# Wq folded into the keys of a cross-attention, with the order of a software pipeline changed around it

**Profile.** The page is one execution under the profiler, slowest core; times in us unless marked ns, Lnnn a source line. Parts: engine busy times, 40 slices in busy tenths (PEclk is TensorE's granted clock), DMA queues, the critical chain, the costliest instruction groups (busy, mean ns, idle before and its releaser), DMA issues. The chain is left out here.

```text
span 2632.7 us, 51215 instructions
## 1 busy us (share of the span) xinstructions
PE 2504.6 (95%) x18661; PEld 1594.6 (61%) x18722; DVE 2175.0 (83%) x4011; ACT 1808.6 (69%) x2864; POOL 1070.3 (41%) x1242
## 2 busy tenths in 40 slices
PE   7999999999999999999999999869999999999974
PEld 4555566566566566566566656557767677676742
DVE  7999688888889888888889978527888888888876
ACT  7887587587587687587678657415777677777753
POOL 1223233243332232333333323214766757666763
PEclk9999999999999999999999999989999999999997
DMA  6553343332343343253253243050000000000000
GB/s 189 182 180 108 137 148 132 121 142 99 123 142 116 130 148 129 92 178 131 100 184 145 82 142 114 21 220 13 22 21 22 22 21 22 25 18 25 13 13 16
DMA packets 98970, 255.84 MB, mean 97 GB/s; under 512 B 10400, under 2 KB 40224, under 8 KB 89376
## 3 DMA queue, kind: packets, MB, share of 16 engines
q1 hardware_dynamic: 98720, 252.54, 28.1%
HBM read 214.23 MB, written 38.27 MB: 96 GB/s over the span
## 5 line engine op out<-in xcount | busy, mean ns | idle before, releaser
L986 DVE SCALAR_TENSOR_TENSOR m_xbc<-m_raw,m_cw,m_xbc 128x512 f32<-128x512 f32 x960 | 810.6, 844 | 144.3 <-ACT m_xbc L755 122.9
L212 PE MATMUL m_pj<-m_xs,m_wp 128*128 128x512 f16 x1536 | 584.5, 381 | 5.2 <-ACT m_zb L765 4.0
L213 PE MATMUL m_pj<-m_xs,m_wp 128*128 128x512 f16 x1536 | 583.8, 380 | 0.0
L214 PE MATMUL m_pj<-m_xs,m_wp 128*128 128x512 f16 x1536 | 583.5, 380 | 0.0
L415 POOL COPY m_tails<-m_raw 128x3 f32<-128x3 f32 x320 | 92.1, 288 | 755.2 <-ACT m_xbc L755 754.9
L754 ACT ACTIVATE m_raw<-m_pj 128x512 f32<-128x512 f32 x320 | 188.8, 590 | 188.7 <-PE m_pj L214 188.3
L214 PEld LDWEIGHTS m_pj<-m_xs,m_wp 128*128 128x128 f16 x1536 | 150.7, 98 | 182.5 <-issue 2.2
L212 PEld LDWEIGHTS m_pj<-m_xs,m_wp 128*128 128x128 f16 x1536 | 153.8, 100 | 165.7 <-issue 9.2
L760 ACT ACTIVATE m_xbc<-m_xbc 128x512 f32<-128x512 f32 x320 | 201.0, 628 | 74.8 <-DVE m_xbc L986 73.7
L755 ACT ACTIVATE m_xbc<-m_pj,m_cb,m_cw 128x512 f32<-128x512 f32 x320 | 246.7, 771 | 0.0
L213 PEld LDWEIGHTS m_pj<-m_xs,m_wp 128*128 128x128 f16 x1536 | 150.6, 98 | 152.7 <-issue 1.4
(11 more groups left out here) (243 smaller groups left out, 5866.2 us busy)
## 6 DMA issues: line engine op xcount, KB each, us to landing
m_wp<-parts SPq DMA_DIRECT2D x56, 1536.0 KB, 8.5
m_cumB<-cums SPq DMA_DIRECT2D x64, 512.0 KB, 3.7
m_ecB<-ecums SPq DMA_DIRECT2D x128, 128.0 KB, 3.0
parts<-m_wp SPq DMA_DIRECT2D x8, 1536.0 KB, 7.9
m_xin<-in_x SPq DMA_DIRECT2D x8, 1024.0 KB, 11.1
m_xr<-in_x SPq DMA_DIRECT2D x8, 1024.0 KB, 7.2
x<-m_xr SPq DMA_DIRECT2D x32, 256.0 KB, 2.0
late<-in_w1T SPq DMA_DIRECT2D x16, 512.0 KB, 5.3
```

The costliest lines, as they stand in the source:

```text
L212: eng.matmul(out, ahi(k), bhi(k), start=(k == 0), stop=False)
L213: eng.matmul(out, ahi(k), blo(k), start=False, stop=False)
L214: mm = eng.matmul(out, alo(k), bhi(k), start=False, stop=(k == n - 1))
L986: dve.scalar_tensor_tensor(out=acc, in0=raw[t % 2][:, k:k + T], scalar=cw[:, ch:ch + 1, k], in1=acc, op0=ALU.mult, op1=ALU.add).then_inc(S ...
```

**Timings so far.**

| what | value |
|---|---|
| median of three runs | 2635.8 us |
| profiled execution, its time / its span | 2634.43 us / 2632.7 us |
| granted TensorE clock, mean of the span | 0.981 |
| busy: TensorE, VectorE, ScalarE, GpSimd | 2504.6, 2175.0, 1808.6, 1070.3 us |
| one turn of the second phase (GpSimd L1542 at 2200.89, then 2225.94) | 25.05 us |
| first maximum of a turn on VectorE (L1770) starts | 2199.57 |
| VectorE waits for xhi before L1790 in that turn | 0.46 us |
| the eight f32 score products of a chunk (L1592, at 1755.17) | 2.34 us |
| query product: distance between two of its 96 matmuls (L1439 at 2207.01, L1440 at 2207.06) | about 0.055 us |
| exponential of a chunk (L1701) | 1.24 us |
| gain and bias of a chunk's 2048 columns on GpSimd (L1542, L1544) | 4.55 us each |

**Reference program.**

```python
def xattn(q, kv, Wq, Wk, Wv, Wo, bo):
    qh = (q @ Wq).reshape(B, N, 16, 64).transpose(0, 2, 1, 3)
    kh, vh = (heads of kv @ Wk, kv @ Wv)
    scores = jnp.einsum('bhnd,bhmd->bhnm', qh, kh) * 64 ** -0.5
    out = jnp.einsum('bhnm,bhmd->bhnd', softmax(scores), vh)
    return out.transpose(0, 2, 1, 3).reshape(B, N, 1024) @ Wo + bo

def ffn(x, ...):
    h = bitlinear(layernorm(x, ln1_g, ln1_b), w1, b1)      # 512 -> 2048, 8-bit rows, ternary weights
    h = layernorm(gelu(h), ln2_g, ln2_b)
    return bitlinear(h, w2, b2)                            # 2048 -> 512
x = _layernorm(x + xattn(x, ctx, ...)); x = _layernorm(x + ffn(x, ...))
```

**Change tried.** The first phase no longer cuts Wq; it loads Wq whole into a buffer shared by both phases, and issues the loads of the first two weight pieces at the head of step 8, ahead of the stores of that step. The second phase turns Wq, multiplies it into the keys of each batch (`fold`), keeps the result in two f16 parts (`kf`), and takes the scores straight from the input's two parts. The order of the steps within a turn is changed on TensorE, ScalarE and VectorE. In the last turns two chunks' gain and bias run on VectorE. Several tiles move or share storage.

```diff
-ABS, SPLIT, ROUND = ..., (KD * DI + KI * DM) // 512, ...
+ABS, SPLIT, ROUND = ..., KI * DM // 512, ...
@@ mixer, SyncE
             for it in range(N):
                 blk, j = it // PAIRS, it % PAIRS
+                s = it - FIRST
+                if s == 0:
+                    sp.wait_ge(S["lo_cut"], PAIRS * FILLS + 2 * KD)
+                    load_part(0)
+                    load_part(1)
...
-                s = it - FIRST
-                if s == 0: ...                      # the same, behind the stores
...
+            sp.wait_ge(S["pj_full"], (N - 1) * FILLS)
+            sp.dma_start(wq[:, 0:KD - 1, :], raw_q[:, 0:KD - 1, :]).then_inc(S["wq_in"], 16)
+            sp.wait_ge(S["pj_full"], N * FILLS)
+            sp.dma_start(wq[:, KD - 1:KD, :], raw_q[:, KD - 1:KD, :]).then_inc(S["wq_in"], 16)
@@ attention_ffn
+        def on_vector(age, cc):
+            return age is None and cc >= 3
@@ TensorE, turn
-                if live(1, age, cc):
-                    for j in range(PAIRS):
-                        mm = pe.matmul(bank[j // PER_BANK][:, o:o + PW], qT[:, j, :], KB[:, b, j, :], start=True, stop=True)
+                    if m == 0:
+                        turn_wq()                   # 32 transposes
+                        for k in range(KD - 1):
+                            fold(0, k)
+                    if m == 1:
+                        fold(1, 0)
+                if live(2, age, cc): turn_p(0)      # wait p_done
                 if live(4, age, cc): ...            # hqT
-                for half_turn in range(2):          # turn_p x2, first product x2
+                if live(2, age, cc): turn_p(1)
                 if live(0, age, cc): ...            # xT: the input turned
+                if live(4, age, cc): first_product(0); first_product(1)
+                if live(2, age, cc): turn_p(2); turn_p(3)
+                if live(4, age, cc): first_product(2); first_product(3)
+                if m == 0: fold(0, KD - 1)
+                if m == 1: fold(1, 1)
                 ...                                 # probabilities times V, h2q turned
                 if live(0, age, cc):
-                    for gr in range(2):
-                        for i in range(4):          # query product, 8 x 12 matmuls of 128 columns
-                            mm = split_matmul(pe, bank[gr][:, i * P:(i + 1) * P], wqhi/wqlo, xhi/xlo, KD)
+                    for gr in range(3):             # scores, 3 x 12 matmuls of 462, 462, 308 columns
+                        if live(1, age, cc):
+                            pe.wait_ge(S["p_sub"], (m - 1) * 3 + gr + 1)
+                        split_matmul(pe, bank[gr][:, 0:w], lambda k: xhi[:, k, :], lambda k: xlo[:, k, :],
+                                     lambda k: kf[:, b, 0, k, cols], lambda k: kf[:, b, 1, k, cols], KD)
+                if m == 1: fold(1, 2); fold(1, 3)
@@ ScalarE, the order within a turn
-  hqT, put_p 0-3, exponential, xhi, ohi x2, GELU, h2T x2, square, qT x2, normalise, h2q
+  put_p 0, hqT, put_p 1, xhi, put_p 2-3, ohi x2, exponential, h2T x2, GELU, square, normalise, h2q
@@ VectorE, the order within a turn, up to the low parts of the attention (the rest stands)
-  maxima x3, hidden 0-1, subtract x3, hidden 2-3, xlo, olo x2
+  hidden 0-1, maxima x3, hidden 2-3, xlo, subtract x3, olo x2
@@ VectorE, whole
+                if whole and on_vector(age, cc):
+                    dve.tensor_tensor(hid, hid, g2[:, :], ALU.mult).then_inc(S["g2_mul"], 1)
+                    dve.tensor_tensor(hid, hid, n2[:, :], ALU.add).then_inc(S["n2_add"], 1)
```

More of the change, by code:

```diff
@@ L75, in mixer @@
         made = [sc[0], sc[1], psY, sc[0]]
-        wp = [sb(f"wp{i}", [P, FILLS, 2, KD, P], F16) for i in range(2)]
+        each = FILLS * KD * P
+        wp = [wide[:, i * each:(i + 1) * each].bitcast(F16).rearrange("p (i s k n) -> p i s k n", i=FILLS, s=2, k=KD) for i in range(2)]
+        flat_wp = [wide[:, i * each:(i + 1) * each].bitcast(F16) for i in range(2)]
         wdt = sb("wdt", [P, 2, KD, H], F16)
@@ L1421, in attention_ffn @@
         hm, hs, hr = (sb(n, [P, H]) for n in ("hm", "hs", "hr"))
[L1422 to L1429, removed]
+        spare = late[:, NC * DM + DM // 2:B * PAIRS * PW]
+        st = {n: spare[:, i * 6:(i + 1) * 6].rearrange("p (o s) -> p o s", o=1) for i, n in enumerate("cdf")}
+        mv = {n: spare[:, 18 + i * 2:20 + i * 2] for i, n in enumerate("cdf")}
+        vr = {n: spare[:, 24 + i:25 + i] for i, n in enumerate("cdef")}
+        rs = {n: spare[:, 28 + i:29 + i] for i, n in enumerate("cdef")}
+        gsum, gsq, nm, nmr = (spare[:, i:i + 1] for i in range(32, 36))
+        mx, qs = spare[:, 36:38], spare[:, 38:40]
+        k1, k2 = spare[:, 40:44], spare[:, 44:48]
         S = {n: ctx.enter_context(nc.semaphore("a_" + n)) for n in (
-            "held bo_in rows_in const_set q_in o_in w1_in w2_in "
+            "held bo_in rows_in const_set o_in w1_in w2_in wq_T wqT_act wqT_dve fold_full fold_hi fold_lo "
             "xa_in0 xa_in1 x1b_set x2b_set pw_c pw_d pw_e pw_f g2_mul n2_add "
-            "xT xhi xlo q_full q_put sc_full p_sub p_exp p_done pstep ptT ptput pv_full ohi olo wo_full "
+            "xT xhi xlo sc_full p_sub p_exp p_done pstep ptT ptput pv_full ohi olo wo_full "
             "cst x2_set dst_ hq_set hq_T hqT_put f1_full h1_set gelu est squared h_norm qst h2_set h2_T h2T_put f2_full fst_ out_set stored0 stored1").split()}
@@ L1537, in turn @@
                 c = cc % NC
-                if live(5, age, cc):
+                if live(5, age, cc) and not on_vector(age, cc):
                     hid = h1[:, (cc - 5) % 2, :]
@@ L1564, in turn @@
                     power("c", m - 2, "cst", 4)
+                    if isinstance(m, int) and m == 2:
+                        pool.wait_ge(S["fold_full"], B * FOLDS)
                     pool.wait_ge(S["x2_set"], m - 1)
@@ L1574, in _, with turn_wq, fold @@
         def _(pe):
-            pe.wait_ge(S["const_set"], 5)
             def weights_in(m):
-                for at, name, count in ((0, "q_in", 32), (2, "o_in", 32), (4, "w1_in", 16), (6, "w2_in", 16)):
+                for at, name, count in ((2, "o_in", 32), (4, "w1_in", 16), (6, "w2_in", 16)):
                     if m == at:
                         pe.wait_ge(S[name], count)
+            def turn_wq():
+                for j in range(KI):
+                    for k in range(KD):
+                        tr = pe.transpose(bank[j][:, k * P:(k + 1) * P], wq[:, k, j * P:(j + 1) * P], ident[:, :])
+                    tr.then_inc(S["wq_T"], 1)
+            def fold(b, k):
+                for gr in range(3):
+                    g, dst, _, _ = fold_part(b, k, gr)
+                    if g < 3:
+                        pe.wait_ge(S["wqT_act"], g + 2)
+                        pe.wait_ge(S["wqT_dve"], g + 2)
+                    if g >= 4:
+                        pe.wait_ge(S["fold_lo"], g - 3)
+                    for i, j in enumerate(range(gr * PER_BANK, min(PAIRS, (gr + 1) * PER_BANK))):
+                        mm = pe.matmul(dst[:, i * PW:(i + 1) * PW], wqT[:, j, k * P:(k + 1) * P], KB[:, b, j, :], start=True, stop=True)
+                    mm.then_inc(S["fold_full"], 1)
             def turn(m, cc, age, n):
@@ L1585, in turn, with turn_p, first_product @@
                     weights_in(m)
-                if live(1, age, cc):
-                    b = ((cc - 1) % (B * NC)) // NC
-                    pe.wait_ge(S["q_put"], 2 * m)
-                    for j in range(PAIRS):
-                        o = (j % PER_BANK) * PW
-                        mm = pe.matmul(bank[j // PER_BANK][:, o:o + PW], qT[:, j, :], KB[:, b, j, :], start=True, stop=True)
-                    mm.then_inc(S["sc_full"], 1)
+                    if m == 0:
+                        pe.wait_ge(S["const_set"], 5)
+                        turn_wq()
[3 more added lines that the diff above has]
+                        fold(1, 0)
+                    if m == 2:
+                        pe.wait_ge(S["fold_lo"], B * FOLDS)
+                def turn_p(gr):
+                    if gr >= 2:
+                        pe.wait_ge(S["ptput"], (m - 2) * 4 + gr - 1)
+                    elif live(3, age, cc):
+                        pe.wait_ge(S["olo"], (m - 2) * 2)
+                    for i in range(4):
+                        h = gr * 4 + i
+                        tr = pe.transpose(bank[3 + gr % 2][0:M_CTX, i * P:(i + 1) * P], pr[:, cc % 2, h * M_CTX:(h + 1) * M_CTX], ident[:, :])
+                    tr.then_inc(S["ptT"], 1)
+                def first_product(gr):
+                    if gr >= 2:
+                        pe.wait_ge(S["h1_set"], (m - 4) * 4 + gr - 1)
+                    for k in range(KD):
+                        mm = pe.matmul(bank[5 + gr % 2][:, :], hqT[:, k * P:(k + 1) * P], w1q[:, k, gr * 512:(gr + 1) * 512],
+                                       start=(k == 0), stop=(k == KD - 1))
+                    mm.then_inc(S["f1_full"], 1)
```

(133 more changed lines are left out.)

93 lines of the change are left out of this document (45 added, 48 removed).

**Estimate beforehand.** TensorE, 98% busy, looked like the limit, but in-order VectorE's turn was as tight and would set the pace. The sum was 2635.8 + 52 (28 turns) + 12 (start) - 5 (first phase) - 8 (end) = 2687 us, range 2640 to 2710 us.

**After the run.** Slower: a run takes 3.0% more time than it did.

| | before | after |
|---|---|---|
| median of the runs | 2635.2 us (4 runs) | 2712.5 us (4 runs, 2711.84 to 2714.01) |
| ratio | | 1.0296, 95% interval 1.028 to 1.0312 |
| span of the profiled execution | 2632.7 us | 2709.7 us |
| granted TensorE clock, mean of the span | 0.981 | 0.970 |
| busy: TensorE, VectorE, ScalarE, GpSimd | 2504.6, 2175.0, 1808.6, 1070.3 us | 2508.6, 2183.1, 1798.5, 1054.1 us |

The change costs 77 us. Every engine is busy about as long as before, TensorE too, although it has some 2300 matmuls fewer.

The account below looks back on a forecast made before the run.

Parts of the forecast that it names:

- the direction: Whole kernel: slower by over 0.2%, chance 0.75; faster by over 0.2%, 0.20; within 0.2%, 0.05.
- the wait: VectorE, second phase: the wait for the GELU's sum after the row sum grows from 1.43 to 3.8 us, 2.6 us more.
- TensorE's saving: Second phase: products of 5.3 and 2.34 us go, 6.2 us come; TensorE alone needs about 23.8 us a turn.
- The turn: Second phase: 25.05 us becomes about 26.9 us, with 0.46 us (xhi) and 0.3 us (square) coming back.
- 28 x 1.9 = +52 us, and TensorE idles: Second phase, turns 4 to 31: each of 28 turns grows by 1.9 us, +52 us in all, while TensorE idles.
- which the forecast had hidden: ScalarE's exponential, second phase: taken as hidden behind VectorE's low parts.
- The start: Turning Wq and first fold cost roughly 14 us, second fold some more, query weights' load no longer waits: +12 us.
- the old wait: Start: the wait for the query weights' load, which the forecast said would go, without giving its size.
- The first phase: First phase: eight fewer weight pieces save 5 us.
- The end: End of the kernel: two chunks' gain and bias run on VectorE, saving 8 us.

**Why the prediction was too low: the direction and the wait were right, two terms of the sum were not.**

The forecast was 2687 us, within 2640 to 2710; measured were 2712.5 us.

The main cause of the slowdown is the place of the GELU on ScalarE. VectorE runs its list in order. In a turn of the second phase (25.05 us) it was idle for 3.2 us, and its largest wait, 1.21 us, was for the GELU's sum. The change puts the GELU behind the two copies of h2T, and the exponential behind the copies of the attention; the wait became 3.70 us. With the GELU alone put back ahead of the copies the changed kernel took 2646.4 us instead of 2712.5 us; with the GELU alone moved behind the copies the old kernel took 2677.0 us instead of 2637.1 us.

Point by point:

- TensorE's saving. Forecast: TensorE alone would need 23.8 us of a turn, and this saving brings nothing, because VectorE's list is as tight. Right: with the GELU and the input of the opening turns put back, TensorE is busy 23.9 us of a turn that still takes 25.58 us. TensorE's 98% before the change did not show that VectorE's list filled the turn as well. The forecast's own terms (25.05 - 5.3 - 2.34 + 6.2) give 23.6 us and not 23.8 us, a slip without weight here.
- The turn. Forecast: a wait of 3.8 us and a turn of 26.9 us. Measured: 3.70 us and 27.03 us in the shortest turns. Right, but for a wait of 0.35 us for the exponential, which the forecast had hidden.
- The step that failed is the term "28 x 1.9 = +52 us, and TensorE idles": the 28 turns cost 90.0 us. It took TensorE's idle time as free. Of the 90.0 us, 28 x 1.98 = 55.4 us is the longer turn. TensorE now waits 2.8 to 3.2 us a turn for the quantised rows, and behind such waits its granted clock fell from 1.00 to 0.50 in most turns (2.4 to 1.2 GHz), just as it began the products that VectorE waits for; many of these turns took 28.5 to 29.5 us. With that gap filled by matmuls without use, the clock was 1.00 outside the turns that open a pass (0.98 in one) and the 28 turns took 23.3 us less, though TensorE had more to do. In the old kernel with the GELU alone moved, TensorE waited 1.5 us a turn, the clock stayed at 1.00 and the 28 turns grew by 40.6 us only: part of the price of the late GELU came from the work that the change took off TensorE.
- The other 11 us of the 90.0 us lie nearly all in the three turns that open a pass of the hardware loop. The loop issues the input's load at its head, and the changed TensorE order needs it early in the turn: it waits 4.9 to 5.2 us, where the old order had the first products ahead of it. The clock is low behind this wait too (0.50 for 4 us in the first of the turns), and the share of each was not separated. With the input turned behind the first products in those three turns, and the GELU put back, the kernel took 2636.1 us instead of 2646.4 us (1.5 instead of 9.2 us above the kernel before on the same chip). The forecast has no term for the input's new place. That kernel is level in the sum only: its 28 turns still take 17.3 us more than before the change, some 0.5 us a turn. By the timeline this is the exponential's new place, which was not put back alone; shorter pieces before and behind the 28 turns make up for it.
- The start was forecast at +12 us and came out at -0.8 us, 12.8 us off in the other direction. Turning Wq took 6.0 us on TensorE and the first nine groups of the fold 6.5 us, but the old kernel had TensorE waiting 13.9 us for the cut query weights there. In the changed kernel its longest wait there is 6.7 us. The forecast named the old wait but took next to nothing off for it: about 14 us for the first fold and some more for the second came to +12 us.
- The first phase was forecast at -5 us, for eight fewer weight pieces, and gave -5.3 us, but for another reason: with the loads of the first pieces put back behind the stores, and still eight pieces fewer, the first phase ended at 1717.3 us, as the old one did on the same chip; with the loads where the change has them it ended there at 1709.3 and 1711.1 us. The number was right by luck.
- The end, forecast at -8 us for two chunks' gain and bias on VectorE, gave -6.9 us. It was read from the two traces and not tried alone.

The pieces are -5.3 - 0.8 + 90.0 - 6.9 = +77.0 us, the difference of the two profiled spans.

The Trainium skill, in "TensorE: Matmul & The Clock Gate", section "HAM oscillation — how this bites in real kernels", describes a matmul kernel whose TensorE waits for a DMA in every round and then starts each round at the low clock. This trace agrees in kind, with VectorE in the DMA's place, but not in every turn: waits of 2.81 us and of 3.20 us (at 2212.1 and 2185.1 us) were followed by the full clock, one of 3.04 us by half of it, and one of 2.82 us, at 2295.9 us, by half of it too.

What stays open is why the clock fell in some turns and not in others; the length of the wait alone does not tell. The kernel with only the input's place changed shows how loose this is: its runs lie between 2687.0 and 2706.7 us.

**What to carry to other kernels.**

Before counting on a saving on an engine that is 98% busy, add up one turn of every other in-order engine from the timeline, its waits included. Here VectorE's list filled the turn as TensorE's did, and 1.9 us of copies put ahead of one ScalarE step cost 66 us. When a change makes TensorE wait in each turn, price the low clock too, and check it by filling the gap with unused matmuls. A step moved forward in a turn brings its inputs' deadlines forward with it; here the load issued at the head of the hardware loop was the one that came 5 us late. And a sum that comes out level can hide a loss: compare the pieces.

**What the runs showed of the hardware that was not expected.**

Adding 12 matmuls of 512 columns a turn made the kernel 20 us faster (2712.5 to 2692.6 us): the granted clock, averaged over a turn, was 1.00 in the ordinary turns (0.98 in one) instead of 0.90 to 1.00.

A load of ScalarE's function table cost its own 1.28 us and no more: the GELU began at 2226.28, 0.01 us after the load's end, and the load began 0.02 us after the copies. The Trainium skill, in "ScalarE: Activation LUTs", section "What ACT_TABLE_LOAD costs", has about 1.28 us for the load and a further 1.38 us or so of draining. This trace confirms the first (1.28 us) and does not show the second; the measurement decides.

Two VectorE steps stood nearly still beside long steps of GpSimd. At the end of the kernel before, a step of 0.43 us (its median) took 4.53 us beside GpSimd's 4.58 us multiplication, and the next, of 0.54 us, took 4.72 us beside GpSimd's addition of 4.57 us. It is not so with every step: in the middle of the phase L1762 ran beside the same multiplication at its usual 0.7 us. No run here separates what makes the difference.

```profile
2577.13 4.53 DVE L1883 TENSOR_SCALAR a_hq<-a_big 128x512 bf16<-128x512 f32 x1
2581.57 4.72 DVE L1898 TENSOR_SCALAR a_ob<-a_ob,a_mvf,a_rsf 128x512 f32<-128x512 f32 x1
```

```profile
2576.79 4.58 POOL L1542 TENSOR_TENSOR a_big<-a_big,a_g 128x2048 f32<-128x2048 f32 x1
2581.45 4.57 POOL L1544 TENSOR_TENSOR a_big<-a_big,a_n 128x2048 f32<-128x2048 f32 x1
```
